# A moved wait and result rows in 4 KB pieces in an eight-stage vision kernel

## The chip, the cores and the metric

The kernel runs on one core of a Trainium2 chip. Its time is that of one execution on the device, in microseconds. The time before is the median of three runs. One further execution was profiled; all durations, starts and waits below are from that one. Engines are named as in the profile: PE (TensorE matrix products, with PEld for its weight loads), DVE (VectorE), ACT (ScalarE), POOL (GpSimd) and SP (SyncE, which here only issues transfers).

## What is computed

The reference runs four blocks over an input of 4 images, 128 channels and 32 x 32 pixels, that is 4096 tokens of 128 numbers. Each block adds a token mixer and then a feed-forward part to the residual. The part that the change touches is this (cut; the top two experts of eight serve each token):

```python
x = x + _L0_conv_ref(_ln_c(x), ...)                 # stage 0: deformable convolution
t = t + _L0_ffn_ref(_ln_t(t), router_w, w1, w2, w3) # stage 1: gated experts, top 2 of 8
x = x + _L1_conv_ref(_ln_c(x), ...)                 # stage 2: mask
t = t + _L1_ffn_ref(...)                            # stage 3: experts, all of them computed
x = x + _L2_conv_ref(...)                           # stage 4: linear attention
t = t + _L2_ffn_ref(...)                            # stage 5: experts, all of them computed
x = x + _L3_conv_ref(...)                           # stage 6: clusters (normalised features, soft assignment)
t = t + _L3_ffn_ref(...)                            # stage 7: experts, top 2 of 8

def _L3_ffn_ref(x, Wg, bg, W1, b1, W2, b2):
    gate_logits = xf @ Wg + bg
    top_w, top_i = jax.lax.top_k(gate_logits, TOP_K)
    top_w = jax.nn.softmax(top_w, axis=-1)
    ...
    for e in range(E):
        h = jax.nn.gelu(xf @ W1[e] + b1[e], approximate=False)
        out = out + w_dense[:, e:e + 1] * (h @ W2[e] + b2[e])
```

## The kernel before

The residual `xT` (128 channels by 4096 tokens) stays on chip and is handled in eight chunks of 512 tokens (`NCH` chunks of `CH`). Every engine runs its own written order of instructions; semaphores join them. A helper `step` makes DVE wait for the instruction that it has just issued.

Stages 1 and 7 are sparse: each of the 4096 tokens goes to two experts, and the 8192 pairs (token, choice) are sorted by expert into 71 tiles of 128 rows (`NST`). DVE computes for each tile position a number `listed_i` in `index_sparse_dve`. Its low bits give the row of the token in DRAM (`x_rows`, index 0, for the gather), the whole gives the row of the result (`y_rows`, index 1, for the scatter). A tile that is not full has numbers past the end, which the scatter leaves out. Then DVE computes the experts' numbers (`ids_dve`), the token weights (`weights_dve`) and enters the tile loop. In that loop POOL gathers 128 rows of 512 bytes (L993, ring of 12 buffers), PE turns them and multiplies, ACT and DVE apply the curve, and POOL scatters the 128 result rows to `y_rows` (L998, ring of four buffers). POOL's order is twelve gathers, then scatter and gather by turns, and at last scatters alone.

At the end of stages 1 and 7 comes the combine. `y_rows` holds all first choices in token order and then all second choices. For each chunk SP issues two loads of 256 KB, one for each choice (`combine_sync`, L1019); on chip a partition holds four tokens of each, so a load consists of 512 pieces of 512 bytes. There is room for four chunks (`COMBINE_RING`), and from the fifth on SP waits until PE has turned the chunk four before it (`summed`). ACT weights the first choice (`weigh_act`, L1029; in stage 1 DVE does it for every other chunk, L1060), POOL weights the second (`combine_pool`, L1044), DVE adds the two (`pair_dve`, L1062), PE turns the sum back to channels (`turn_sum_pe`, L1051), and DVE adds it to the residual (`add_sum_dve`, L1066). In stage 1 the same loops also hold the normalisation for stage 2 (L228, L241, L245, L250, L254, L285), and the load of the mask factor follows on SP (L2258). In stage 7 SP writes each finished chunk out (L2282), behind the loads in its order.

Stage 6 begins with a normalisation too (`norm6_act`, `norm6_dve`). PE takes the mean off (L228), ACT squares (L245), PE averages the squares (L241), and ACT takes the logarithm (L250). A second logarithm and exponential give the length of each token's vector; the exponential (`length_exp`, L1913) needs a constant, `c6.raised`. DVE sets eight columns of ones (L1930) and that constant (L1931) after its last add of stage 5, and ACT waits for it ahead of its first square:

```python
nc.scalar.preload_act_table_set(LN_EXP)
act.wait_ge(c6.ones, 1)
square_act(act, 6, 0)
```

Of the kernel before, what the change touches and what calls it, by code (L numbers as in the profile page):

```python
# [14 lines left out]
I32 = mybir.dt.int32  # L15
# [9 lines left out]
CH = 512  # L25
# [30 lines left out]
GATHER_RING, SCATTER_RING, COMBINE_RING = 12, 4, 4  # L56
# [42 lines left out]
def metaformer(nc, a, out, first=0, last=8):  # L99
    ctx = ExitStack()  # L100
    with ctx:
# [637 lines left out]
        def yin(m):  # L739

            home = flat[:] if m.s == 7 else xpad_flat[:, 0:N]
            return home.rearrange("p (r k t c) -> p r k t c", r=COMBINE_RING, k=2, t=TPC)
# [98 lines left out]
        def index_sparse_dve(dve, m, step):  # L841
# [7 lines left out]
            nc.vector.tensor_single_scalar(t_.index[:, 1].bitcast(I32), t_.listed_i[:], SKIP - 1, ALU.bitwise_and).then_inc(t_.index_ready.sem, 1)  # L849
# [161 lines left out]
        def combine_sync(sp, m):  # L1011
            for v in range(SCATTER_RING):
                sp.wait_ge(*t_.scattered[v].at(16 * (m.r + 1) * ring_uses(NST, SCATTER_RING, v)))
            for i in range(NCH):
                if i >= COMBINE_RING:
                    sp.wait_ge(*t_.summed.at(m.r * NCH + i - COMBINE_RING + 1))
                for k in range(2):
                    src = m.y_rows[k * N + i * CH:k * N + (i + 1) * CH].rearrange("(t p) c -> p t c", p=TILE)
                    sp.dma_start(yin(m)[:, i % COMBINE_RING, k], src).then_inc(t_.y_in[i % COMBINE_RING].sem, 16)  # L1019

        def y_landed(eng, m, i):
            eng.wait_ge(*t_.y_in[i % COMBINE_RING].at(32 * (m.r * (NCH // COMBINE_RING) + i // COMBINE_RING + 1)))

        def weigh_act(act, m, i):

            y_landed(act, m, i)
            for t in range(TPC):
                y0 = yin(m)[:, i % COMBINE_RING, 0, t, :]
# [11 lines left out]
        def combine_pool(pool, m):  # L1040
            for i in range(NCH):
                y_landed(pool, m, i)
                y1 = yin(m)[:, i % COMBINE_RING, 1]
                nc.gpsimd.tensor_tensor(y1, y1, weight[:, 2, i * TPC:(i + 1) * TPC].unsqueeze(2).to_broadcast([TILE, TPC, C]), ALU.mult).then_inc(t_.scaled1.sem, 1)  # L1044

        def turn_sum_pe(pe, m, i):
# [3 lines left out]
            for t in range(TPC):  # L1050
                mm = nc.tensor.transpose(ps[6 + i % 2][:, t * TILE:(t + 1) * TILE], yin(m)[:, i % COMBINE_RING, 0, t, :], ident[:])  # L1051
            mm.then_inc(t_.summed.sem, 1)

        def pair_dve(dve, m, i, step):
            y0, y1 = (yin(m)[:, i % COMBINE_RING, k] for k in range(2))
# [71 lines left out]
        def sparse_dve(dve, m, step):  # L1127
# [3 lines left out]
            ids_dve(dve, m, step)  # L1131
            weights_dve(dve, m, step)
# [292 lines left out]
        t_.y_in = [Signal(x_in[b], 16 if b else 0) for b in range(COMBINE_RING)]  # L1425
# [477 lines left out]
        def norm6_act(act):  # L1903
# [6 lines left out]
            def length_exp(i):  # L1910
                nr = silu[:, i % 2]
                act.wait_ge(c6.len_log, i + 1)
                nc.scalar.activation(nr, nr, ACT.Exp, scale=-0.5, bias=c6.raised[:, 0:1]).then_inc(c6.len_ready, 1)  # L1913

            nc.scalar.preload_act_table_set(LN_EXP)
            act.wait_ge(c6.ones, 1)
# [563 lines left out]
```

## Time and profile before

| | us |
|---|---|
| median of three runs | 1462.39 |
| lowest and highest of the three | 1461.63, 1468.63 |
| the profiled execution | 1467.34 |
| its span, first to last instruction | 1465.5 |
| PE busy | 1136.0 |
| DVE busy | 823.5 |
| ACT busy | 725.2 |
| POOL busy | 595.1 |

The busy times are sums over eight stages with different limits, so they say where engines work, not what sets the end. For that the profile has a chain: from the last instruction back, at each step, to what released it. Starts are counted from the start of the span.

### The profile page before, as it was taken

How to read it: one execution, taken by the hardware profiler on the slowest of the kernel's cores; microseconds unless marked ns; L12 is line 12 of the kernel's file. 1: busy time of each engine (PE TensorE's matmuls, PEld its weight loads, DVE VectorE, ACT ScalarE, POOL GpSimd, SP SyncE). 2: the span in 40 equal slices, each digit the busy share in tenths (PEclk: the TensorE clock that was granted, in tenths of full speed). 3: DMA queues.
4: the chain of work that ended last, by engine and by line, in shares of the span. 5: the costliest groups of instructions: out<-in, count | busy, mean ns of one | idle time of the engine just before them, and what ended most of it. 6: DMA issues, size and time to landing. Idle time of an engine off the chain costs nothing. (4 is left out here: it accounts for less than half of the span.)

```text
span 1465.5 us, 19423 instructions
## 1 busy us (share of the span) xinstructions
PE 1136.0 (78%) x5427; PEld 742.8 (51%) x5427; DVE 823.5 (56%) x1982; ACT 725.2 (49%) x1555; POOL 595.1 (41%) x605
## 2 busy tenths in 40 slices
PE   7466667655574999977589988699996886899993
PEld 2354455444443877653345535355552445576662
DVE  2797776778757322227668845555566227443333
ACT  5454433333354444437344466666667255455453
POOL 4777777777501777761000000100001000677773
PEclk9688777866676999998789999799999897899996
DMA  7778778769602111127498600020001102111115
GB/s 212 221 231 279 233 242 277 225 208 293 188 8 61 53 49 51 50 76 210 129 170 166 128 1 0 25 92 0 1 1 72 58 1 58 44 50 51 52 49 176
DMA packets 118069, 164.61 MB, mean 112 GB/s; under 512 B 23764, under 2 KB 81256, under 8 KB 117485
## 3 DMA queue, kind: packets, MB, share of 16 engines
q0 software_dynamic: 32128, 93.24, 20.6%
q1 hardware_dynamic: 85551, 69.60, 17.9%
q8 instruction: 51, 0.84, 0.2%
q14 instruction: 51, 0.42, 0.1%
q10 hardware_dynamic: 288, 0.52, 0.1%
HBM read 143.68 MB, written 20.54 MB: 112 GB/s over the span
## 5 line engine op out<-in xcount | busy, mean ns | idle before, releaser
L2402 POOL DMA_INDIRECT arena<-quad_table,index x256 | 251.1, 981 | 88.1 <-issue 74.3
L2128 DVE SCALAR_TENSOR_TENSOR spare<-arena,corner,spare 128x128 f32<-128x128 f32 x768 | 225.8, 348 | 74.7 <-ACT spare L1681 67.7
L993 POOL DMA_INDIRECT arena<-x_rows,sparse_index x142 | 137.7, 969 | 228.7 <-DVE sparse_index L849 186.0
L869 PE MATMUL bank<-wbig,arena 128*128 x426 | 171.3, 512 | 0.0
L998 POOL DMA_INDIRECT y_rows<-scaled,sparse_index x142 | 143.3, 1009 | 48.8 <-issue 38.9
L1577 PE MATMUL bank<-hid,deform_w 128*128 128x128 f32 x558 | 111.5, 383 | 42.9 <-ACT hid L1691 42.9
L1681 ACT ACTIVATE spare<-arena,corner 128x128 f32<-128x128 f32 x256 | 85.2, 394 | 114.3 <-DMA arena<-quad_table,index 92.0
L886 PE MATMUL bank<-wbig,hid 128*128 (+1 forms) x994 | 134.9, 276 | 0.0
L1571 PE MATMUL bank<-ident,spare 128*128 128x128 f32 x279 | 56.2, 331 | 96.9 <-DVE spare L2128 96.5
L1577 PEld LDWEIGHTS bank<-hid,deform_w 128*128 128x128 f32 x558 | 104.0, 288 | 53.2 <-ACT hid L1691 53.2
L886 PEld LDWEIGHTS bank<-wbig,hid 128*128 128x128 f32 (+1 forms) x994 | 122.7, 192 | 0.2 <-issue 0.2
L615 PE MATMUL bank<-hid_r,quad_r 128*128 128x512 f32 x128 | 101.2, 791 | 6.6 <-DVE flat_r L644 6.6
L1217 POOL MEMSET xpad<- 128x4624 f32 x1 | 4.0, 3952 | 246.2 <-DVE xT L1891 246.2
L1571 PEld LDWEIGHTS bank<-ident,spare 128*128 128x128 f32 x279 | 35.5, 164 | 118.7 <-DVE spare L2128 89.0
L1433 POOL COPY xpad<-hid 128x512 f32<-128x512 f32 x8 | 4.9, 617 | 206.8 <-DVE hid L1945 205.5
L693 DVE TENSOR_TENSOR xT<-xT,scaled 128x512 f32<-128x512 f32 x128 | 87.2, 681 | 0.2
L926 ACT ACTIVATE hid<-silu 128x512 f32<-128x512 f32 x71 | 44.7, 630 | 85.0 <-DVE silu L957 85.0
L685 DVE SCALAR_TENSOR_TENSOR scaled<-bank,moe_bo,arena 128x512 f32<-128x512 f32 x64 | 48.1, 752 | 68.6 <-PE bank L1161 61.4
L877 PE MATMUL bank<-ident,hid 128*128 128x128 f32 x497 | 80.7, 279 | 6.7 <-DVE hid L952 3.5
L932 ACT COPY hid<-bank 128x384 f32<-128x384 f32 (+1 forms) x142 | 74.4, 524 | 15.4 <-PE bank L877 15.2
L228 PE MATMUL bank<-xT,centre 128*128 128x512 f32 x112 | 63.6, 669 | 23.2 <-DVE flat L285 7.3
L869 PEld LDWEIGHTS bank<-wbig,arena 128*128 128x128 f32 x426 | 71.9, 196 | 15.8 <-issue 2.4
(337 smaller groups left out, 2237.9 us busy)
## 6 DMA issues: line engine op xcount, KB each, us to landing
arena<-gates_dram SPq DMA_DIRECT2D x5, 2048.0 KB, 14.1
arena<-gates_dram SPq DMA_DIRECT2D x5, 1280.0 KB, 13.6
wbig<-_L_conv_embedding_inputs SPq DMA_DIRECT2D x16, 392.0 KB, 6.4
quad_table<-rowmaj SPq DMA_DIRECT2D x16, 256.0 KB, 4.6
arena<-quad_table,index POOLq DMA_INDIRECT x256, 3.8
x_rows<-rowmaj SPq DMA_DIRECT2D x16, 256.0 KB, 2.4
xpad<-y_rows SPq DMA_DIRECT2D x16, 256.0 KB, 3.4
flat<-y_rows SPq DMA_DIRECT2D x16, 256.0 KB, 3.8
```

Source lines behind the costliest of these rows:

```text
L615: nc.tensor.matmul(bank, high, x_high(i), start=True, stop=False)
L693: nc.vector.tensor_tensor(xi, xi, scaled[:, q % 2], ALU.add).then_inc(added[m.s], 1)
L869: mm = nc.tensor.matmul(ps[1 + 2 * part + j % 2][:, 0:wide], t_.x[:, j % 2], wbig[:, at], start=True, stop=True)
L877: mm = nc.tensor.transpose(ps[5][:, n * TILE:(n + 1) * TILE], t_.hid[:, j % 2, n * TILE:(n + 1) * TILE], ident[:])
L886: mm = nc.tensor.matmul(ps[6 + j % 2][:, 0:C], t_.hidT[0:hn, j % 2, n * TILE:(n + 1) * TILE], w2, start=n == 0, stop=n == M - 1)
L993: nc.gpsimd.indirect_dma_start(out=t_.xin[:, j % GATHER_RING], out_offset=None, in_=m.x_rows, in_offset=row).then_inc(t_.gathered[j % GATH ...
L998: nc.gpsimd.indirect_dma_start(out=m.y_rows, out_offset=row, in_=t_.y[:, j % SCATTER_RING], in_offset=None, bounds_check=2 * N - 1, oob_is ...
L1571: mm = nc.tensor.transpose(ps[TR[k // 4]][:, (k % 4) * TILE:(k % 4 + 1) * TILE], d.sample[:, u, k, :], ident[:])
L1577: mm = nc.tensor.matmul(ps[YB][:, 0:TILE], d.w[:, k, :], d.sampleT[:, u, k, :], start=k == 0, stop=k == TAPS - 1)
L1681: ins = nc.scalar.activation(d.sample[:, u, k, :], quads(u, k)[:, 0:C], ACT.Copy, scale=d.corner[:, 0, at:at + 1])
L2128: ins = nc.vector.scalar_tensor_tensor(dst, src, w, dst, ALU.mult, ALU.add)
L2402: nc.gpsimd.indirect_dma_start(out=quads(u, k), out_offset=None, in_=d.table[t // IT], in_offset=row).then_inc(d.gathered[u][k // 3], 16)
```

## The change

There are two edits. The first moves ACT's wait for the constant from the head of stage 6 into `length_exp`, just ahead of its use.

The second lays the result rows out anew. In `y_rows` a chunk of 512 tokens now has 1024 rows in a block: by partition, then choice, then the four tokens of the partition. A partition's eight rows lie together, so one load of 512 KB a chunk takes 128 pieces of 4 KB. The room on chip is eight chunks: the upper half of `arena` is added, and each chunk has a semaphore of its own. SP's wait for `summed` is gone. The scatter's index has to follow: `home_dve` moves the bits of `listed_i` into the new places with eleven instructions in place of one, each waiting for the one before, between `ids_dve` and `weights_dve`. The arithmetic on the rows stays.

```diff
-GATHER_RING, SCATTER_RING, COMBINE_RING = 12, 4, 4
+GATHER_RING, SCATTER_RING = 12, 4
...
-        def yin(m):
-
-            home = flat[:] if m.s == 7 else xpad_flat[:, 0:N]
-            return home.rearrange("p (r k t c) -> p r k t c", r=COMBINE_RING, k=2, t=TPC)
+        def yin(m, i):
+
+            home = arena[:, N:2 * N] if i >= NCH // 2 else flat[:] if m.s == 7 else xpad_flat[:, 0:N]
+            return home.rearrange("p (r k t c) -> p r k t c", r=NCH // 2, k=2, t=TPC)[:, i % (NCH // 2)]
...
-            nc.vector.tensor_single_scalar(t_.index[:, 1].bitcast(I32), t_.listed_i[:], SKIP - 1, ALU.bitwise_and).then_inc(t_.index_ready.sem, 1)
+
+        def home_dve(dve, m, step):
+
+            at, part = t_.index[:, 1].bitcast(I32), t_.listed[:].bitcast(I32)
+
+            def bits(dst, mask, by, left):
+                step(nc.vector.tensor_single_scalar(dst, t_.listed_i[:], mask, ALU.bitwise_and))
+                return nc.vector.tensor_single_scalar(dst, dst, by, ALU.logical_shift_left if left else ALU.logical_shift_right)
+
+            step(bits(at, SKIP // 2 + NCH * CH - CH, 1, True))
+            for n, (mask, by, left) in enumerate(((TILE - 1, 3, True), (N, 10, False), (TPC * TILE - TILE, 7, False))):
+                step(bits(part, mask, by, left))
+                ins = nc.vector.tensor_tensor(at, at, part, ALU.bitwise_or)
+                if n < 2:
+                    step(ins)
+            ins.then_inc(t_.index_ready.sem, 1)
...
             for i in range(NCH):
-                if i >= COMBINE_RING:
-                    sp.wait_ge(*t_.summed.at(m.r * NCH + i - COMBINE_RING + 1))
-                for k in range(2):
-                    src = m.y_rows[k * N + i * CH:k * N + (i + 1) * CH].rearrange("(t p) c -> p t c", p=TILE)
-                    sp.dma_start(yin(m)[:, i % COMBINE_RING, k], src).then_inc(t_.y_in[i % COMBINE_RING].sem, 16)
+                src = m.y_rows[i * 2 * CH:(i + 1) * 2 * CH].rearrange("(p k t) c -> p k t c", k=2, t=TPC)
+                sp.dma_start(yin(m, i), src).then_inc(t_.y_in[i].sem, 16)
...
             ids_dve(dve, m, step)
+            home_dve(dve, m, step)
             weights_dve(dve, m, step)
...
             def length_exp(i):
                 nr = silu[:, i % 2]
                 act.wait_ge(c6.len_log, i + 1)
+                act.wait_ge(c6.ones, 1)
                 nc.scalar.activation(nr, nr, ACT.Exp, scale=-0.5, bias=c6.raised[:, 0:1]).then_inc(c6.len_ready, 1)
 
             nc.scalar.preload_act_table_set(LN_EXP)
-            act.wait_ge(c6.ones, 1)
             square_act(act, 6, 0)
```

## Rows read from the trace of the kernel before

**Rows 1.** The head of the profile page.

```profile
span 1465.5 us, 19423 instructions
```

**Rows 2.** The chain at the head of stage 6: start, us, what.

```profile
1108.62 0.02 DVE vlad_raised L1931
```

**Rows 3.** Timeline there: start, us, engine, line, operation, out<-in, [idle before <-releaser].

```profile
1104.83 1.28 ACT L1915 ACT_TABLE_LOAD   x1
...
1105.83 1.88 PE L228 MATMUL bank<-xT,centre 128*128 128x512 f32 x4
...
1108.66 1.09 ACT L245 ACTIVATE squares<-bank 128x512 f32<-128x512 f32 x2 [2.55 <-DVE vlad_raised L1931]
...
1110.47 0.69 ACT L250 ACTIVATE rstd<-bank,eps 128x512 f32<-128x512 f32 x1 [0.73 <-PE bank L241]
```

**Rows 4.** The chain at the end of stage 7.

```profile
1438.08 0.36 SPq L1019
```

**Rows 5.** Stage 7's combine by windows; transfer rates from 1440 to 1462 in 40 bins.

```profile
1441.71:1456.12 14.41, 7.25 (x27) 4.85 (x28) 8.43 (x13) 8.95 (x28) 7.83 (x7) 0.50 0.97 281
...
GB/s 297 312 237 228 291 322 335 288 297 322 278 292 277 288 216 127 212 317 322 170 267 338 291 214 172 244 348 397 402 399 402 413 399 298 104 156 369 15 350 104
```

**Rows 6.** Groups by line, 1437 to 1466: busy, mean ns, idle before, releasers.

```profile
L1029 ACT ACTIVATE flat<-flat,weight 128x128 f32<-128x128 f32 x32 | 10.2, 391 | 14.1 <-DMA flat<-y_rows 14.1
...
L1062 DVE TENSOR_TENSOR flat<-flat 128x512 f32<-128x512 f32 x8 | 5.5, 693 | 14.2 <-ACT flat L1029 13.8 <-POOL flat L1044 0.4
```

**Rows 7.** Groups by line, 653 to 690, stage 1's combine.

```profile
L1062 DVE TENSOR_TENSOR xpad<-xpad 128x512 f32<-128x512 f32 x8 | 8.5, 1058 | 8.8 <-ACT xpad L1029 8.6
```

**Rows 8.** Timeline of stage 1, index to first scatter.

```profile
466.41 0.20 DVE L848 TENSOR_SCALAR sparse_index<-sparse_listed_i 128x71 int32<-128x71 int32 x1
...
469.88 0.94 POOL L993 DMA_INDIRECT arena<-x_rows,sparse_index  x1 [0.30 <-issue]
...
474.68 0.51 DVE L952 TENSOR_TENSOR hid<-silu,bank 128x341 f32<-128x341 f32 x1 [3.67 <-ACT silu L921]
...
482.35 1.01 POOL L998 DMA_INDIRECT y_rows<-scaled,sparse_index  x1 [0.30 <-DVE scaled L966]
```

**Rows 9.** Timeline of stage 7, index to first tile.

```profile
1248.92 1.04 POOL L993 DMA_INDIRECT arena<-x_rows,sparse_index  x1 [112.19 <-DVE sparse_index L849]
...
1255.81 0.69 DVE L957 TENSOR_TENSOR silu<-bank,xpad 128x512 f32<-128x512 f32 x1 [4.92 <-PE bank L869]
```

**Rows 10.** POOL's groups by line, 467 to 653.

```profile
L998 POOL DMA_INDIRECT y_rows<-scaled,sparse_index x71 | 71.7, 1010 | 22.7 <-issue 19.7 <-DVE scaled L966 3.0
```

**Rows 11.** Who waited for `y_rows` (us, times), and its transfers' landing.

```profile
  DVE scaled L966: 80.0, 46
...
DMA to landing us min/median/max: 2.1/2.3/5.6
```

**Rows 12.** Timeline of stage 7's combine.

```profile
1441.71 1.28 ACT L1029 ACTIVATE flat<-flat,weight 128x128 f32<-128x128 f32 x4 [8.63 <-DMA flat<-y_rows]
...
1447.95 1.23 POOL L1044 TENSOR_TENSOR flat<-flat,weight 128x512 f32<-128x512 f32 x1 [0.59 <-DMA flat<-y_rows]
...
1456.12 1.28 ACT L1029 ACTIVATE flat<-flat,weight 128x128 f32<-128x128 f32 x4 [1.38 <-DMA flat<-y_rows]
...
1457.43 0.69 DVE L1062 TENSOR_TENSOR flat<-flat 128x512 f32<-128x512 f32 x1 [1.34 <-ACT flat L1029]
```

**Rows 13.** Timeline of stage 1's combine.

```profile
656.77 1.03 POOL L1044 TENSOR_TENSOR xpad<-xpad,weight 128x512 f32<-128x512 f32 x1 [4.87 <-DMA xpad<-y_rows]
...
660.85 1.26 POOL L1044 TENSOR_TENSOR xpad<-xpad,weight 128x512 f32<-128x512 f32 x1 [0.78 <-DMA xpad<-y_rows]
661.24 1.41 DVE L1062 TENSOR_TENSOR xpad<-xpad 128x512 f32<-128x512 f32 x1
...
670.94 0.89 DVE L1062 TENSOR_TENSOR xpad<-xpad 128x512 f32<-128x512 f32 x1 [0.21 <-ACT xpad L1029]
...
673.90 1.44 DVE L1062 TENSOR_TENSOR xpad<-xpad 128x512 f32<-128x512 f32 x1
```

More of the change, by code:

```diff
@@ L1014, in combine_sync @@
             for i in range(NCH):
-                if i >= COMBINE_RING:
-                    sp.wait_ge(*t_.summed.at(m.r * NCH + i - COMBINE_RING + 1))
-                for k in range(2):
-                    src = m.y_rows[k * N + i * CH:k * N + (i + 1) * CH].rearrange("(t p) c -> p t c", p=TILE)
-                    sp.dma_start(yin(m)[:, i % COMBINE_RING, k], src).then_inc(t_.y_in[i % COMBINE_RING].sem, 16)
+                src = m.y_rows[i * 2 * CH:(i + 1) * 2 * CH].rearrange("(p k t) c -> p k t c", k=2, t=TPC)
+                sp.dma_start(yin(m, i), src).then_inc(t_.y_in[i].sem, 16)
         def y_landed(eng, m, i):
-            eng.wait_ge(*t_.y_in[i % COMBINE_RING].at(32 * (m.r * (NCH // COMBINE_RING) + i // COMBINE_RING + 1)))
+            eng.wait_ge(*t_.y_in[i].at(16 * (m.r + 1)))
         def weigh_act(act, m, i):
@@ L1027, in weigh_act @@
             for t in range(TPC):
-                y0 = yin(m)[:, i % COMBINE_RING, 0, t, :]
+                y0 = yin(m, i)[:, 0, t, :]
                 ins = nc.scalar.activation(y0, y0, ACT.Copy, scale=weight[:, 3, i * TPC + t:i * TPC + t + 1])
@@ L1042, in combine_pool @@
                 y_landed(pool, m, i)
-                y1 = yin(m)[:, i % COMBINE_RING, 1]
+                y1 = yin(m, i)[:, 1]
                 nc.gpsimd.tensor_tensor(y1, y1, weight[:, 2, i * TPC:(i + 1) * TPC].unsqueeze(2).to_broadcast([TILE, TPC, C]), ALU.mult).then_inc(t_.scaled1.sem, 1)
@@ L1050, in turn_sum_pe @@
             for t in range(TPC):
-                mm = nc.tensor.transpose(ps[6 + i % 2][:, t * TILE:(t + 1) * TILE], yin(m)[:, i % COMBINE_RING, 0, t, :], ident[:])
+                mm = nc.tensor.transpose(ps[6 + i % 2][:, t * TILE:(t + 1) * TILE], yin(m, i)[:, 0, t, :], ident[:])
             mm.then_inc(t_.summed.sem, 1)
         def pair_dve(dve, m, i, step):
-            y0, y1 = (yin(m)[:, i % COMBINE_RING, k] for k in range(2))
+            y0, y1 = (yin(m, i)[:, k] for k in range(2))
             if by_act(m, i):
@@ L1424, in metaformer @@
         t_.scattered = [Signal(sem(f"scattered{u}"), 0) for u in range(SCATTER_RING)]
-        t_.y_in = [Signal(x_in[b], 16 if b else 0) for b in range(COMBINE_RING)]
+        t_.y_in = [Signal(x_in[b], 16 if b else 0) for b in range(B)]
+        t_.y_in += [Signal(load_sem[n], 16 * len(loads[n])) for n in ("conv0_w", "conv0", "const", "centre")]
         def fill_pool(pool, v, ready):
```

## The prediction

> **What bounds the kernel.** I read the page first, for the span of 1465.5 us [rows 1]; the profiled execution took 1467.34 us, so 1.84 us lie around the span. No engine is the bound throughout, so each edit has to be priced where it acts, from the chain of waits and the timeline there. There are four places: the head of stage 6, the result loads and sums ("combine") at the end of stages 1 and 7, and the index arithmetic ahead of the tile loops of stages 1 and 7.
>
> At the head of stage 6 the chain goes from DVE's last residual add over nine memsets to the constant at L1931, and only then to ACT's first square [rows 2]. The reader is to see that ACT had been idle 2.55 us when the square starts at 1108.66, with its own table load long over, and that PE had run the centring products (L228) since 1105.83 [rows 3].
>
> At the end of stage 7 the chain alternates between SP's issues at L1019, from 1438.08 on [rows 4], and landings of `flat<-y_rows`. From the first chunk to the last the DMA engines are 0.97 busy and move 281 GB/s; while mostly result rows are written out, in pieces of 2 KB, the bins of the finer view reach 397 to 413 GB/s [rows 5]. So the loads are limited by the throughput of 512-byte pieces. ACT's weighting (L1029) waits 14.1 us for landings, and DVE's pair sum (L1062) 13.8 us for ACT [rows 6].
>
> In stage 1 the same loads are woven into the norm of the next stage. There DVE's pair waits 8.8 us before its eight runs, not 14.2, yet is busy 8.5 us, not 5.5 [rows 6, 7]: the sums go round by themselves, DVE pair, PE turn, DVE add, with the loads ahead of them and the pairs lengthened.
>
> **The wait on the constant.** It goes from ACT's head to `length_exp`. Without it the first square waits for its centring product. PE's 1.88 us row from 1105.83 holds four passes for two chunks [rows 3]; the passes are 0.43 us apart, the row's start to its end less the 0.59 of the last, divided by three. So the first product ends at 1105.83 + 0.43 + 0.59 = 1106.85 and the second at 1107.71. ACT's table load ends at 1106.11, before both. The first square runs 1106.89 to 1107.49; the first variance product (L241) follows the second centring product in PE's order, so it starts at about 1107.7, not 1109.31. That moves ACT's first logarithm (L250) from 1110.47 to about 1108.85: **1.6 us**. The ends are 0, if some wait I have not seen takes its place, and 1.81, the whole of 1108.66 - 1106.85. The memsets are covered: DVE ends them at 1108.64 [rows 2], and its next work is the maximum behind L250, later than that. The moved wait is met by then, as `length_exp` comes after the logarithm. What follows in stage 6 hangs on this chain, so the gain goes through; SP's load behind the last add is not touched.
>
> **The index.** L849 goes; eleven dependent instructions on the same 128x71 integers come, behind the ids and ahead of the weights. L848, L849's like, takes 0.20 [rows 8]; with an estimated 0.03 of waiting behind each that is 11 x 0.23 = 2.5 us. Queued behind them on DVE are the weights and the first `hidden_out` of the tiles. DVE sits idle 3.67 us before that in stage 1 and 4.92 us in stage 7 [rows 8, 9], so 2.5 us vanish there; beyond 3.67 each further microsecond would count. POOL needs the new index for its first scatter at 482.35 [rows 8], some 10 us after it would be ready. The gathers wait on L848 alone. Cost **0**, with up to 2 x 1.6 us as the bad end (below).
>
> POOL sets the pace of the tile loops: of its idle time before scatters, 19.7 us of 22.7 in stage 1 is gaps between its own instructions [rows 10]. So a delay of the gathers would count in full. During the weights of stage 1, with DVE busy, POOL's gathers stay at 0.94 us behind gaps of 0.30 [rows 8]; I take that no such delay comes.
>
> **The rows in 4 KB pieces, stage 7.** Sixteen loads of 256 KB become eight of 512 KB, and none waits for a sum. The first load's start, 1438.08, stays, and I leave the first landing at 1441.71 (bounds 0.4 us either way: half as many issues, but twice the bytes in the one). Landings before: 1441.71 to 1456.12 [rows 12], 2.06 us apart. At 400 GB/s a chunk of 524 KB takes 1.31 us, at 281 GB/s 1.87 us. The last lands at 1450.9 by the one and at 1454.8 by the other. No row shows a load in 4 KB pieces by itself; 400 is nearest, since the written pieces of 2 KB are the nearest in size. Then compute is next: ACT needs 1.28 us a chunk, and POOL and DVE hinder each other. A POOL multiply alone is 1.03 us [rows 13], but 1.23 where it meets DVE's pair [rows 12], and in stage 1 a pair that meets a multiply takes up to 1.44 us against 0.69 [rows 12, 13]; the one at 661.24 ends at 662.65, 0.54 after the multiply from 660.85. So the two take turns: 1.04 + 0.55 and two short gaps, 1.65 us a chunk. The last pair then ends at 1441.71 + 1.35 + 7 x 1.65 + 0.69 = 1455.3, where before it ended at 1457.43 + 0.69 = 1458.12: **2.8 us**. The turn, the last add and the output behind it stay. Bounds: landing at 281 GB/s without turns gives 1454.8 + 1.32 + 0.69 = 1456.8, a gain of 1.3; 400 GB/s without turns gives 1452.9, a gain of 5.2.
>
> **The same in stage 1.** The landings are not what the adds wait for, so only the meetings of POOL and DVE shift. Five of the eight pairs are lengthened; together the eight take 8.5 us, 8 x 0.69 = 5.52 less meetings, so the meetings cost 2.95 us [rows 7]. With all multiplies done by about 668.4 (656.77, seven landings of 1.4 us, one multiply and the turns), the two late ones, 0.89 and 1.44 against 0.69 [rows 13], give back 0.95, and when I lay out multiplies, pairs, turns and adds chunk by chunk from 656.77 with these durations, the fourth add comes about 0.4 us sooner: **1.4 us** at the last add. Bounds: none is blocked, +2.95; or the first four pairs and two weightings are each blocked for 0.9, 5.4 in place of 2.0, which leaves 0.95 - 3.4 = -2.4. The mask factor is loaded right behind, now sooner, and is used only after the norm.
>
> **Sum.** 1.6 + 2.8 + 1.4 = 5.8 us: 1467.34 becomes about 1461.5. The median of the three runs shown, 1462.39, is 4.95 below the profiled execution; the same gain on it gives 1456.6 us, 0.40% less. Half a per cent (7.3 us) is about what a measurement of this kernel can tell from no change, so the likeliest outcome counts as the same.
>
> **Rivals.**
> *Larger gain, 1452.5 us:* multiplies and pairs don't take turns steadily, because ACT's weighting ends just before the next landing. Then stage 7 gives 5.2, stage 1 up to 2.95, and with 1.6 the sum is 9.8. For it: before, DVE waited for POOL 0.4 us only in stage 7 [rows 6]. Against it: the landings were 2.06 us apart then. Chance 0.27.
>
> *The index arithmetic holds up POOL, 1459.8 us:* eight of the new instructions are of L848's kind. If each stopped POOL's gathers for its 0.20 us, 1.6 us would be lost in each of two POOL-paced stages, 3.2 in all, and 5.8 becomes 2.6. For it: the first gather of stage 7 takes 1.04 us rather than 0.94 [rows 9]. Against it: the even gathers of stage 1. The Trainium skill has the rule for this (SBUF — State Buffer, "SBUF: two separate sides"): while DVE runs an operation in a two-port mode, GpSimd can't write descriptors for its transfers. By that rule the sum would be 2.6; the gathers of stage 1 do not show it. Chance 0.13.
>
> *Pieces are not faster, 1459.5 us:* the last landing by 281 GB/s, stage 1 at 0: 1.6 + 1.3 = 2.9. Against it: the 397 to 413 GB/s. Chance 0.10.
>
> *Slower, scatters land late, about 1475 us:* each scatter now writes 512-byte rows 4 KB apart by partition, which no row shows. A slot of the ring of four is reused after 4 x 2.6 = 10.4 us in the steady part (a scatter, a gather and their gaps, [rows 8]); 1.0 of issue, 2.3 of landing (median, [rows 11]) and 0.3 of DVE copy leave 6.8 us spare. So landing decides only beyond 9.1 us; then each further microsecond costs 59 / 4 = 15 us a stage, while below that only the last scatter of each stage counts. At 9.3 us: 2 x 3 + 2 x 7.2 = 20, less 5.8, is 14 us slower; 1462.4 + 14 = 1476. For it: DVE already waits on scatters 80.0 us in 46 cases [rows 11]; these are waits for the ring ahead of need. Chance 0.06.
>
> My forecast has 0.44. The likeliest case alone is 1454.5 to 1458.5. The range reaches to the larger gain and to both small ones, 1451.5 to 1462. Faster by over 0.5%: the larger gain and a third of the upper side of the forecast, 0.36. Slower 0.07. The same takes 0.57.
>
> **What would show it.** At the head of stage 6 L245 starts right behind L228, under 1107; if it waits on something new, step one is wrong. DVE's idle time before the first `hidden_out` falls by about 2.5 us to 1.2 and 2.4, and POOL's first gathers stay 1.25 apart. In both combines the first and last landing (L1029, L1044) lie about 10 us apart, not 14 to 17, L1044 no longer waits long, and L1062 in stage 7 shows 1.2 to 1.4 us instead of 0.69; if it stays 0.69 the larger gain is right. L1019's issues follow each other with no wait. Scatter landings stay near 2.3 us. The prediction is wrong if the landings stay 1.8 us apart, or if the tile loops change their length.

## The result

| | kernel before | changed kernel |
|---|---|---|
| median time, us | 1464.64 (1460.53 to 1470.04, 22 runs) | 1460.56 (1453.64 to 1465.12, 22 runs) |
| ratio to before, 95% interval | 1 | 0.9968 (0.9956 to 0.998) |
| span of the profiled execution, us | 1465.5 [rows 1] | 1460.4 |

The change takes 0.32% off, 4.7 us, with an interval from 2.9 to 6.4 us. That is within the half per cent which the prediction called the same; by its interval it is a small gain. The forecast ratio was 1456.6 / 1462.39 = 0.9960.

The time is not made up as the prediction had it, though. The table cuts the span at the starts of events that every kernel here has: the index (DVE's first sparse_index), the first result load, the last add, ACT's table load at the head of stage 6 and its first logarithm there. The last column is a second execution of the changed kernel, run as an experiment (below). All in us.

| stretch | before | changed | forecast of the difference | changed, second execution |
|---|---|---|---|---|
| stage 1, index to first result load | 186.74 | 186.44 | 0 | 186.27 |
| stage 1, first load to last add | 28.04 | 29.40 | -1.4 | 27.87 |
| last add to the head of stage 6 | 423.64 | 429.87 | 0 | 427.46 |
| head of stage 6, table load to first logarithm | 5.64 | 3.87 | -1.6 | 3.87 |
| first logarithm to the index of stage 7 | 137.44 | 135.15 | 0 | 134.44 |
| stage 7, index to first result load | 190.17 | 189.80 | 0 | 189.73 |
| stage 7, first load to last add | 21.25 | 17.48 | -2.8 | 17.65 |
| last add to the end of the span | 6.2 | 5.4 | 0 | 5.4 |

Five stretches moved otherwise than forecast: both combines, both stretches between the last add of stage 1 and the index of stage 7 that no edit touches, and the end. The places of the edits, and stage 3, are read first in the profile of the changed kernel; the experiments follow.

**Head of stage 6.** Timeline of the changed kernel; it answers to [rows 3].

```profile
1108.75 1.28 ACT L1930 ACT_TABLE_LOAD   x1
...
1109.75 1.88 PE L228 MATMUL bank<-xT,centre 128*128 128x512 f32 x4
...
1110.80 0.60 ACT L245 ACTIVATE squares<-bank 128x512 f32<-128x512 f32 x1 [0.77 <-PE bank L228]
...
1111.46 1.12 PE L241 MATMUL bank<-squares,mean 128*128 128x512 f32 x2
...
1112.49 0.06 DVE L1945 MEMSET vlad_raised<- 128x1 f32 x1
1112.62 0.69 ACT L250 ACTIVATE rstd<-bank,eps 128x512 f32<-128x512 f32 x1 [0.36 <-PE bank L241]
```

The square waits 0.77 us for its centring product and for nothing else. The constant is ready at 1112.55, 1.75 us after the square has begun, and nobody waits for it. The stretch is 1.77 us shorter.

**The index.** Timeline of the changed kernel in stages 1 and 7; it answers to [rows 8, 9].

```profile
463.04 0.20 DVE L848 TENSOR_SCALAR sparse_index<-sparse_listed_i 128x71 int32<-128x71 int32 x1
...
465.12 0.20 DVE L855 TENSOR_SCALAR sparse_index<-sparse_listed_i 128x71 int32<-128x71 int32 x1
...
465.81 0.41 DVE L856 TENSOR_SCALAR sparse_listed<-sparse_listed 128x71 int32<-128x71 int32 x1
...
467.73 0.28 DVE L861 TENSOR_TENSOR sparse_index<-sparse_index,sparse_listed 128x71 int32<-128x71 int32 x1
...
471.31 0.51 DVE L967 TENSOR_TENSOR hid<-silu,bank 128x341 f32<-128x341 f32 x1 [0.81 <-ACT silu L936]
...
1255.67 0.69 DVE L972 TENSOR_TENSOR silu<-bank,xpad 128x512 f32<-128x512 f32 x1 [2.36 <-PE bank L884]
```

DVE's idle time before its first tile falls from 3.67 to 0.81 us and from 4.92 to 2.36, and the tile starts as long after the index as before (8.27 and 7.90 us in both kernels).

**Stage 7's combine.** Timeline of the changed kernel, then its transfer rates from 1437.5 to 1452 in 40 bins; they answer to [rows 4 to 6, 12].

```profile
1437.57 1.76 SPq L1031 DMA_DIRECT2D flat<-y_rows  x4
1439.37 2.06 SPq L1031 DMA_DIRECT2D arena<-y_rows  x4
...
1441.15 1.03 POOL L1056 TENSOR_TENSOR flat<-flat,weight 128x512 f32<-128x512 f32 x1 [4.81 <-DMA flat<-y_rows]
1442.39 1.03 POOL L1056 TENSOR_TENSOR flat<-flat,weight 128x512 f32<-128x512 f32 x1 [0.20 <-DMA flat<-y_rows]
...
1443.64 2.67 POOL L1056 TENSOR_TENSOR flat<-flat,weight 128x512 f32<-128x512 f32 x2 [0.22 <-DMA flat<-y_rows]
...
1446.28 5.83 POOL L1056 TENSOR_TENSOR arena<-arena,weight 128x512 f32<-128x512 f32 x4
1446.78 0.67 DVE L1078 TENSOR_TENSOR xT<-xT,bank 128x512 f32<-128x512 f32 x1
...
1447.38 0.93 DVE L1074 TENSOR_TENSOR flat<-flat 128x512 f32<-128x512 f32 x1
1448.23 0.67 DVE L1078 TENSOR_TENSOR xT<-xT,bank 128x512 f32<-128x512 f32 x1
...
1448.83 0.92 DVE L1074 TENSOR_TENSOR arena<-arena 128x512 f32<-128x512 f32 x1
...
1455.05 0.69 DVE L1078 TENSOR_TENSOR xT<-xT,bank 128x512 f32<-128x512 f32 x1 [0.51 <-PE bank L1063]
```

```profile
GB/s 0 0 68 192 249 169 362 441 429 395 429 396 373 429 418 384 452 418 396 429 418 418 429 418 407 430 395 373 271 249 350 362 395 356 412 390 424 390 412 367
```

SP issues all eight loads in 4 us with no wait. POOL finds a new chunk 1.24 and 1.25 us after the last, where before the landings lay 2.06 us apart, and from 1440.0 to 1447.6, while chunks come in, every bin of the rate lies at 373 to 452 GB/s, where the mean over the combine was 281. From 1444 on neither POOL nor DVE waits for a transfer: POOL's last four multiplies take 1.46 us each, one behind the other, and DVE's pair comes every 1.45 us.

**Stage 1's combine.** Timeline of its beginning in the changed kernel, then the whole of it as a window (busy us of PE, PEld, DVE, ACT and POOL with counts; granted clock, DMA share, GB/s); they answer to [rows 7, 13].

```profile
654.04 0.69 DVE L1074 TENSOR_TENSOR xpad<-xpad 128x512 f32<-128x512 f32 x1 [7.94 <-ACT xpad L1041]
654.11 1.52 POOL L1056 TENSOR_TENSOR xpad<-xpad,weight 128x512 f32<-128x512 f32 x1 [0.29 <-DMA xpad<-y_rows]
...
656.32 1.04 POOL L1056 TENSOR_TENSOR xpad<-xpad,weight 128x512 f32<-128x512 f32 x1 [0.69 <-DMA xpad<-y_rows]
656.55 1.36 DVE L1072 TENSOR_TENSOR xpad<-xpad,weight 128x512 f32<-128x512 f32 x1
...
657.60 1.21 POOL L1056 TENSOR_TENSOR xpad<-xpad,weight 128x512 f32<-128x512 f32 x1 [0.23 <-DMA xpad<-y_rows]
657.95 1.41 DVE L1074 TENSOR_TENSOR xpad<-xpad 128x512 f32<-128x512 f32 x1
...
662.02 1.91 PE L228 MATMUL bank<-xT,centre 128*128 128x512 f32 x2
...
664.81 0.69 DVE L1078 TENSOR_TENSOR xT<-xT,bank 128x512 f32<-128x512 f32 x1 [2.96 <-PE bank L1063]
```

```profile
649.48:678.88 29.40, 21.39 (x59) 9.20 (x60) 17.06 (x25) 15.53 (x35) 9.51 (x8) 0.74 0.54 215
```

The multiplies now come early, as forecast, and the late pairs are free (0.69 us each). But the early ones meet DVE's first weighting, which takes 1.36 us in place of 0.68, and the pair behind it, 1.41. PE meanwhile waits, at the lower of its two clocks (a granted clock of 0.50, that is 1.2 GHz, until 15.1 us after the first load; two centring passes take 1.91 us, at the high clock 1.09), and the third add waits 2.96 us for a turn. The kernel before, over its 28.04 us, has a granted clock of 0.82; here it is 0.74.

**Stage 3's expert loop.** It lies far from any edit: eight experts are computed for each of eight chunks, and DVE multiplies by gates that SP loads from memory as broadcasts. The longest stretch between two table loads of ACT frames it, 733.99 to 844.65 before, 734.78 to 847.83 in the changed kernel. The transfer view of that stretch in the kernel before, the queue (packets, MB, share of 16 engines) and the large loads (count, size, median us to landing):

```profile
q1 hardware_dynamic: 13642, 16.82, 78.7%
...
arena<-gates_dram SPq DMA_DIRECT2D x4, 2048.0 KB, 14.4
```

The same view of the changed kernel:

```profile
q1 hardware_dynamic: 13642, 16.82, 59.9%
...
arena<-gates_dram SPq DMA_DIRECT2D x4, 2048.0 KB, 15.0
```

The number of packets and the bytes are the same, the packets take less time in all, and still the large loads land later; DVE waits 11.3 us for them in the list of waits, where it was 10.2, and the loop is 2.4 us longer. One execution could not have told this from chance; the experiments below do. Of the 6.2 us in the table's third row another 3.1 lie just ahead of the loop, where ten microseconds have a granted clock of 0.67 against 1.00 before; the second execution has 1.00 there too, and not the 3.1 us.

### The profile page after: what moved, and what is told of

Read it like the earlier page. It is cut to its first block and busy times, and to the rows that moved or that the text cites. A ratio compares the mean times of both kernels' runs of the same rounds, so it can differ in the third digit from the quotient of the medians.

```text
span 1460.4 us, 19432 instructions
## 1 busy us (share of the span) xinstructions
PE 1142.4 (78%) x5425; PEld 750.5 (51%) x5427; DVE 828.8 (57%) x2002; ACT 724.6 (50%) x1555; POOL 595.9 (41%) x605
```

## The experiments

All were timed beside the kernel before; ratios are to it, with a 95% interval. The theory at their outset: the moved wait gives 1.8 us and the larger pieces 3.8 us in stage 7, and stage 1 loses because multiplies that come early lengthen DVE's operations. The rivals: the loss is a matter of PE's clock, or of PE's order, or of the one execution.

**The moved wait alone.** On the kernel before:

```diff
+                act.wait_ge(c6.ones, 1)
                 nc.scalar.activation(nr, nr, ACT.Exp, scale=-0.5, bias=c6.raised[:, 0:1]).then_inc(c6.len_ready, 1)
...
-            act.wait_ge(c6.ones, 1)
             square_act(act, 6, 0)
```

> The kernel before with the moved wait alone: length_exp waits for the constant, ACT's head of stage 6 does not. Theory of the prediction: the stretch from ACT's table load to its first logarithm (L250) in stage 6 falls from 5.64 us to about 3.9, as in the changed kernel, so the whole gains 1.6 to 1.8 us; both combines keep their old lengths, about 28.0 us from first load to last add in stage 1 and 21.3 in stage 7. Rival: something else that waits takes the wait's place when the rest of the change is absent, and the stretch stays at 5 us or more, gain 0 to 0.6.

Ratio 0.9978 (0.9963 to 0.9993). The head of stage 6 takes 3.87 us, the combines 28.28 and 21.88. So the 1.77 us belong to the moved wait alone. The rest of stage 6, first logarithm to the index of stage 7, is 134.65 us here and between 134.41 and 135.28 in all thirteen profiles that have the moved wait, against 137.44 in the one profile of before. Whether these 2.2 to 3 us come from the earlier start (PE's clock falls at other places of that stretch) or from the one execution isn't settled: the measured gain of this kernel, 3.2 us with an interval from 1.0 to 5.4, holds both 1.8 and 4.6.

**Stage 1 as before.** On the changed kernel, for stage 1 alone (in part; the homes of the chunks and the waits for the loads go back too):

```diff
+            if m.s == 1:
+                nc.vector.tensor_single_scalar(at, t_.listed_i[:], SKIP - 1, ALU.bitwise_and).then_inc(t_.index_ready.sem, 1)
+                return
...
+                if m.s == 1:
+                    if i >= NCH // 2:
+                        sp.wait_ge(*t_.summed.at(m.r * NCH + i - NCH // 2 + 1))
+                    for k in range(2):
+                        src = m.y_rows[k * N + i * CH:k * N + (i + 1) * CH].rearrange("(t p) c -> p t c", p=TILE)
+                        sp.dma_start(yin(m, i)[:, k], src).then_inc(t_.y_in[i % (NCH // 2)].sem, 16)
+                    continue
```

> The changed kernel, but stage 1 has the old rows of 512 bytes, the old index operation, and its ring of four chunks; stage 7 and stage 6 keep the change. Theory that the loss of 1.36 us in stage 1's combine comes from the early landings: the stretch from first load to last add in stage 1 returns from 29.4 to about 28.0 us, and the whole is 1.1 to 1.4 us faster than the changed kernel. Rival, that the loss was this one execution's low TensorE clock: the stretch stays between 29 and 30 us if the clock is low as long as in the changed kernel's profile, and nothing is gained. Stage 7's combine keeps about 17.5 us in either case.

Ratio 0.9942 (0.9921 to 0.9962), the lowest of all. Stage 1's combine takes 28.53 us, stage 7's 17.60. Against the changed kernel that is 0.26% or 3.8 us less, more than the 0.9 us of the combine. The larger part is in stage 3's loop, 110.93 us, from the same view as above:

```profile
q1 hardware_dynamic: 13642, 16.82, 76.7%
...
arena<-gates_dram SPq DMA_DIRECT2D x4, 2048.0 KB, 14.3
```

Loop length, share and landing are those of before. The intervals of the two ratios still overlap between 0.9956 and 0.9962, so the timing alone would leave some doubt that this version beats the changed kernel; the stretches agree with it.

**Small pieces, eight chunks in flight.** On the changed kernel, in both stages (in part; the wait for a chunk counts both of its loads):

```diff
+            nc.vector.tensor_single_scalar(at, t_.listed_i[:], SKIP - 1, ALU.bitwise_and).then_inc(t_.index_ready.sem, 1)
+            return
...
-                src = m.y_rows[i * 2 * CH:(i + 1) * 2 * CH].rearrange("(p k t) c -> p k t c", k=2, t=TPC)
-                sp.dma_start(yin(m, i), src).then_inc(t_.y_in[i].sem, 16)
+                for k in range(2):
+                    src = m.y_rows[k * N + i * CH:k * N + (i + 1) * CH].rearrange("(t p) c -> p t c", p=TILE)
+                    sp.dma_start(yin(m, i)[:, k], src).then_inc(t_.y_in[i].sem, 16)
```

> The changed kernel with the old layout of the result rows (two loads of 512-byte pieces for each chunk, the one old index operation) but with eight chunks in flight and no wait for the ring. Theory of the prediction, that the loads of stage 7 are bound by the throughput of small pieces: chunks land 1.8 to 2.1 us apart, the stretch from first load to last add in stage 7 is 19.5 to 21.3 us against 17.5 with large pieces and 21.3 before. Rival, that the ring's wait was the bound: landings 1.3 us apart and a stretch of about 17.5 us. In both, DVE's idle time before the first hidden_out returns to about 3.7 us in stage 1 and 4.9 in stage 7, and the tile loops keep their lengths.

Ratio 0.997 (0.9948 to 0.9992). Stage 7's combine takes 20.13 us: 1.1 to 1.8 less than with the ring (21.25, and 21.88 with the moved wait alone), 2.6 more than with large pieces. Its rates from 1437.2 to 1456 in 40 bins:

```profile
GB/s 0 0 44 200 335 317 279 224 236 279 292 308 316 297 272 312 324 319 305 284 295 296 292 291 292 291 290 291 288 291 291 288 297 337 370 392 418 405 410 384
```

With sixteen loads queued and no wait the rate stands near 290 GB/s (224 to 335); it passes 390 only in the last bins, which are output. So the layout, with its larger pieces, is the larger part of the gain, as the prediction had it, and the ring's wait the smaller. Half as many loads come with the larger pieces, and no run parts the two. In stage 1 the combine takes 28.06 us. DVE's idle time is 3.83 us again, and the tile loops keep their lengths. Stage 3's loop takes 112.10 us with a share of 76.8%, much nearer to before, although this kernel has the changed kernel's homes for the chunks, its semaphores and eight chunks in flight. These are thus not what slows stage 3.

**POOL's multiplies left out of stage 1.** The second choice enters the sum unweighted there; only the times are read.

```diff
+                if m.s == 1:
+                    pool.sem_inc(t_.scaled1.sem, 1)
+                    continue
                 nc.gpsimd.tensor_tensor(y1, y1, weight[:, 2, i * TPC:(i + 1) * TPC].unsqueeze(2).to_broadcast([TILE, TPC, C]), ALU.mult).then_inc(t_.scaled1.sem, 1)
```

> The changed kernel without the weighting of the second choice by POOL in stage 1 (the second choice enters the sum unweighted there); the rest is unchanged. Theory that DVE's and POOL's operations lengthen each other on early landings: DVE's first two weightings (L1072) fall from 1.36 to 0.7 us and its pairs (L1074) from 1.4 to 0.9 or 0.7, and the stretch from first load to last add in stage 1 falls from 29.4 us to 26 to 28. Rival, that the low TensorE clock sets that stretch: the first adds still wait for PE's turn (L1063) and the stretch stays at 28.5 to 29.5 us although DVE's operations are short.

Ratio 0.9955 (0.9936 to 0.9974). The combine takes 27.55 us and every pair and weighting of it 0.68 or 0.69. The theory's lengthened operations are gone, and with them 1.85 us of the 29.40. PE's clock stays low until 11.5 us after the first load rather than 15.1; PE is kept waiting less.

**PE kept busy ahead of the combines.** On the changed kernel, with 48 transposes; `warm_pe` is called first in `combine_pe` and in `combine_norm_pe`:

```diff
+        def warm_pe():
+            for _ in range(48):
+                nc.tensor.transpose(ps[5][:, 0:TILE], ident[:], ident[:])
...
+            warm_pe()
```

> The changed kernel with 48 more PE transposes of a constant into a bank that is free there, ahead of the first turn of both combines, so that PE stays busy while it would wait for the first landing. Theory that the low granted clock after PE's idle stretch lengthens stage 1's combine beside the collisions: the clock stays at 1.00 until the first turn or falls later, the turns (L1063) take 0.66 us from the start, centring and variance (L228, L241) 1.0 to 1.1, and the stretch from first load to last add falls from 29.4 us to 26 to 27.5 in stage 1, and by 0.3 to 0.5 in stage 7, where only the last turn stands on the path; the whole gains 2 to 3 us. Rival, that DVE's pairs alone set the first adds: the clock is high but the stretch stays at 28.5 us or more, and the whole gains under 1 us.

Ratio 0.9964 (0.9951 to 0.9976). The combine takes 27.60 us, but not for the reason expected. The transposes end 0.6 us after the first load, PE idles until the first turn, and the granted clock is 0.50 by then. What differs is the phase: POOL's third multiply starts 7.42 us after the first load, not 6.84, just behind DVE's weighting (7.13) rather than ahead of it, and the weighting takes 0.68. Less than a microsecond in a start decides who is blocked.

**PE's order.** On the changed kernel:

```diff
+                if k < NCH:
+                    turn_sum_pe(pe, m, k)
                 if k:
                     take_mean_off(pe, m.s + 1, k - 1)
-                if k < NCH:
-                    turn_sum_pe(pe, m, k)
```

> The changed kernel with PE's order in stage 1's combine changed: the turn of a chunk stands ahead of the centring of the chunk before it. Theory that the order amplifies the late start (a turn that is ready waits for a centring that is not): the first four adds come 1 to 2 us sooner (fourth add 18.1 us after the first load now) and the stretch falls from 29.4 to about 28 us. Rival, that PE's work per chunk (2.8 us at the high clock) or the pairs set the pace: the stretch changes by less than 0.5 us, or grows, since centring comes later and DVE's and ACT's part of the norm with it.

Ratio 1.0041 (1.0027 to 1.0056), and a combine of 37.11 us. The theory is refuted; the rival allowed that it grows, but not by 7.7 us. Timeline of its beginning:

```profile
657.38 1.41 DVE L1074 TENSOR_TENSOR xpad<-xpad 128x512 f32<-128x512 f32 x1
...
658.85 1.11 PE L1063 MATMUL bank<-ident,xpad 128*128 128x128 f32 x4 [3.40 <-DVE xpad L1074]
659.76 1.92 PE L228 MATMUL bank<-xT,centre 128*128 128x512 f32 x2
...
661.71 0.60 ACT L245 ACTIVATE squares<-bank 128x512 f32<-128x512 f32 x1 [8.15 <-PE bank L228]
...
663.50 0.69 DVE L1074 TENSOR_TENSOR xpad<-xpad 128x512 f32<-128x512 f32 x1 [2.81 <-ACT xpad L1041]
```

The centring of a chunk now stands behind the turn of the next, so it waits for DVE's pair; ACT's square waits for the centring, ACT's next weighting stands behind the square, and DVE's next pair waits for that. The ring of waits goes round all three engines for each pair of chunks. The order in the kernel is the one that breaks this ring; it isn't the cause of the loss.

**The multiplies spread, without and with the transposes.** In the first, on the changed kernel; the second has the 48 transposes too.

```diff
                 y_landed(pool, m, i)
+                if m.s == 1 and i >= 2:
+                    pool.wait_ge(*t_.summed.at(m.r * NCH + i - 1))
```

> The changed kernel, all work kept, in which POOL's multiply of chunk i in stage 1 also waits for the turn of chunk i-2, so that the multiplies are spread over the combine instead of all falling on its first 14 us. Theory that the early multiplies meeting DVE's first weighting and pairs cost the 1.4 us: the first weighting (L1072) takes 0.7 us again, the fourth add comes at about 16 to 17 us after the first load rather than 18.1, and the stretch from first load to last add is 27.5 to 28.3 us against 29.4. Rival, that the low clock or PE's order cost it: the stretch stays at 29 us or more.

> Both at once: PE's additional transposes ahead of both combines, and POOL's multiplies of stage 1 spread by the wait for the turn of chunk i-2. If collisions and the low clock both lengthen stage 1's combine and are separate, the stretch from first load to last add is 25 to 26.5 us, less than with either alone, and the whole is 3 to 4 us faster than the changed kernel. If either one of them is the whole of the cause, or PE's 2.8 us per chunk is the bound by then, it equals the better of the two within 0.4 us.

Ratios 0.9949 (0.9927 to 0.997) and 0.9961 (0.9946 to 0.9977); combines of 28.43 and 29.43 us. In the first the first weighting is free (0.68), the fourth add comes at 17.19 rather than 18.09 us, and both the stretch and that add come 0.1 to 0.2 us above what was expected. In the second DVE's very first pair meets POOL's second multiply and takes 1.58 us, which this wait doesn't prevent, and the clock has fallen before the first turn as in the run above. Whether the two causes are separate was left open by it.

**The changed kernel once more.**

> The changed kernel once more, unaltered: a second execution of its profile. It tells how much of stage 1's 29.4 us belongs to the change and how much to the one execution. If the loss belongs to the change, the stretch from first load to last add is 29 to 29.8 us again, with the first weighting (L1072) lengthened to about 1.4 us. If it hangs on where POOL's multiplies happen to fall against DVE's operations, which tenths of a microsecond decide, the stretch lies anywhere between 27.6 (as with the additional transposes, where the first weighting took 0.68) and 29.4. Stage 7's stretch is 17.4 to 17.8 us either way.

Ratio 0.9969 (0.9949 to 0.9988), the same as the first time. Stage 7's combine takes 17.65 us. Stage 1's takes 27.87, with a granted clock of 0.82 (0.74 in the first execution):

```profile
652.96:680.83 27.87, 19.63 (x59) 8.45 (x60) 17.86 (x25) 15.63 (x35) 9.70 (x8) 0.82 0.58 227
```

DVE's first weighting took 0.68 this time; a later pair took 1.58. So the 29.40 was one end of a spread. Three executions with this combine took 29.40, 27.87 and 28.22 (the last from the doubled index, below), 28.5 on average; three with the old one took 28.04, 28.28 and 28.53, 28.3 on average. In stage 1 the change neither gains nor loses anything that these runs can tell. Against 28.5 the run without multiplies gains 0.9 us, not 1.85.

**Longer transposes, without and with multiplies held behind pairs.** 96 in place of 48 in `warm_pe`; in the second also:

```diff
                 y_landed(pool, m, i)
+                if m.s == 1 and i >= 1:
+                    pool.wait_ge(*t_.paired.at(m.r * NCH + i))
```

> The changed kernel with 96 additional PE transposes ahead of both combines instead of 48, so that they end about 5 us after the first load rather than 0.6 us after it, close to the first turn. Theory that the low clock costs time: the granted clock stays at 1.00 through the combine, the turns take 0.66 us and centring and variance about 1.1 from the first chunk on, and the stretch is 25.5 to 27 us in stage 1. Rival, that DVE's pairs set the first adds: the clock is high, the stretch is 27.6 us or more. Stage 7 gains at most 0.5 us, with one turn on the path.

> The 96 transposes, and POOL's multiply of chunk i in stage 1 (from the second on) waits for DVE's pair of chunk i-1, so that it runs beside DVE's add, which reads a bank, and not beside a pair or a weighting. If collisions and clock are separate causes, no pair or weighting is lengthened beyond 1.1 us and the stretch in stage 1 is 25 to 26 us, 0.5 to 1.5 less than with the transposes alone. If PE's work per chunk (2.8 us) is the bound once the clock is high, it equals that with the transposes alone within 0.4 us.

Ratios 0.9974 (0.9958 to 0.9991) and 0.9973 (0.9958 to 0.9989). The combine of stage 1 as one window, 96 transposes alone and then with the multiplies held:

```profile
652.14:679.84 27.70, 24.43 (x110) 13.47 (x108) 16.67 (x24) 15.49 (x35) 10.04 (x8) 0.94 0.57 227
```

```profile
651.04:676.76 25.72, 23.22 (x112) 13.04 (x111) 15.76 (x24) 15.50 (x35) 8.31 (x8) 1.00 0.62 245
```

With the transposes alone the clock is 1.00 until PE runs out of work: a pair takes 1.41 us beside a multiply, PE idles, and the clock falls to 0.50 nine microseconds after the first load. With the multiplies behind the pairs as well, each runs beside DVE's add, no operation is lengthened, the clock is 1.00 throughout, and the stretch is 2.0 us shorter. These two traces show collision and clock as one cause in two steps: a blocked pair leaves PE idle (0.92 us before the second turn, 0.20 with the multiplies held), and the clock falls behind it. It is one execution of each, and 2.0 us stands against a spread of 1.5 between executions of one kernel. In the second PE's 2.8 us per chunk is the bound (the last adds come 2.76 and 2.90 us apart).

Against the changed kernel the whole doesn't gain by it. The first load of stage 1 comes 3.2 to 3.6 us after POOL's last scatter in all four kernels with transposes, 2.24 in the ten without, which takes back 1 us; with 96 of them stage 7's combine takes 18.76 and 18.85, since the second chunk there lands 1.2 us late; and stage 3's loop takes 115.08 and 115.40. Why those landings come later beside the transposes wasn't tried.

**The index arithmetic twice.**

```diff
+            for again in range(2):
+                step(bits(at, SKIP // 2 + NCH * CH - CH, 1, True))
...
```

> The changed kernel with the eleven index instructions done twice. By the prediction's account the index work is covered as long as DVE is idle before the first hidden_out: 0.81 us are left of that in stage 1 and 2.36 in stage 7, another 2.6 us of instructions uses them up, so the first hidden_out of stage 1 comes about 1.9 us later after the index (10.1 us rather than 8.3), that of stage 7 about 0.3 us. If DVE's start sets the loop's end, the stretch from the index to the first result load grows by about 1.9 us in stage 1 (188 us) and the whole by 2. Rival: POOL's gathers and scatters pace the loop and have more slack than the start shows; the stretches stay at 186.2 to 187.3 and about 189.8 us.

Ratio 0.9961 (0.9942 to 0.9979). Timeline: POOL's gathers of stage 1 beside the arithmetic, and DVE's first tile there.

```profile
471.48 0.94 POOL L1009 DMA_INDIRECT arena<-x_rows,sparse_index  x1 [0.30 <-issue]
472.72 0.94 POOL L1009 DMA_INDIRECT arena<-x_rows,sparse_index  x1 [0.30 <-issue]
```

```profile
473.25 0.43 DVE L856 TENSOR_SCALAR sparse_listed<-sparse_listed 128x71 int32<-128x71 int32 x1
...
476.31 0.86 DVE L968 TENSOR_TENSOR hid<-silu,bank 128x341 f32<-128x341 f32 x2
```

The first tile starts 10.80 us after the index rather than 8.27 or 8.56 in the two executions of the changed kernel, and DVE no longer waits before it; in stage 7 it is 9.39 rather than 7.90 or 8.51. The loop of stage 1 takes 187.16 us, where the other kernels without transposes take 186.22 to 187.02, and that of stage 7 takes 191.19, where all others take 189.63 to 190.74. So the cover of the prediction was real, and here it is used up. Of a delay beyond it, 0.1 to 0.9 of some 2.4 us count in stage 1, where the rival's figure holds, so the prediction's "beyond 3.67 each further microsecond would count" is too strict there. In stage 7 it is 0.5 to 1.6 of some 1.2; the whole shows none of it. The gathers don't feel it: the 0.43 us instruction above ends at 473.68, right behind the gather that ends at 473.66.

**What stage 3 says over all runs.** Loop length by the layout of stage 1's result rows, fourteen profiles:

| rows of stage 1 | profiles | loop, us | share of the queue | 2048 KB load lands after, us |
|---|---|---|---|---|
| 512-byte pieces, 16 loads (before, moved wait alone, stage 1 as before, small pieces) | 4 | 110.66, 111.31, 110.93, 112.10 | 75 to 79% | 14.3 to 14.4 |
| 4 KB pieces, 8 loads (all others) | 10 | 113.05 to 116.44, mean 114.66 | 57 to 70% | 14.9 to 15.4 |

The two groups don't overlap in any column. Nor is it the chip: the kernel without multiplies, of the second group, has 114.53 us on the chip on which three of the first were run. The change of stage 1 costs about 3.4 us two stages later. The views show that the same packets spend less time on the engines while the loads land later, as if the load were spread less evenly over the sixteen; no view parts the engines, and no run here varies the number of loads and the layout separately. How the one brings about the other stays open.

## Why the prediction held in sum, and where it didn't

**The moved wait** is right in mechanism and nearly in size: 1.77 us against 1.6. The variance product starts 1.71 us after the centring row's start, not 1.88. The moved wait alone reproduces it.

**The index** is right: cost 0, DVE's idle time 0.81 and 2.36 us where 1.2 and 2.4 were forecast. The eleven instructions took 2.9 us in stage 1, not 2.5, as one takes 0.41 rather than 0.20 and the joining ones 0.23 to 0.28. The rival that they hold up POOL falls: beside twice the arithmetic each gather still takes 0.94 us behind a gap of 0.30. By the rule of the Trainium skill (SBUF — State Buffer, "SBUF: two separate sides") whichever of GpSimd and a DVE operation in a two-port mode starts first has their shared port pair and the other waits. Here DVE's instruction is the one that is lengthened, ending with the gather, and the rule's case of a gather that can't write its descriptors is not seen.

**The pieces in stage 7** are right in mechanism, too small in size. The landings are 1.25 us apart where 1.31 was forecast, and the kernel with small pieces shows that this, not the ring, is most of it. The term that was mis-sized is the turn of POOL and DVE: 1.65 us a chunk forecast, 1.45 measured. DVE's add runs beside the multiply at no cost (0.67), there are no gaps between POOL's multiplies, and the pair adds 0.42 to the multiply's 1.04, not 0.55. The lengthened pair shows 0.93 us, between the 0.69 and the 1.2 to 1.4 that were to tell the cases apart. The stretch gives 3.8 us, not 2.8. Another 0.8 us come after the last add, which the prediction left standing. Outputs land sooner, in 2.4 us (median) rather than 4.0, but that doesn't explain it: with the moved wait alone the last output lands 2.01 us after its issue, in the changed kernel 2.03, and the one still ends 6.2 us after the last add, the other 5.4. The end is short in every kernel whose stage 7 has the large pieces; why stays open. The Trainium skill (DMA: Bandwidth & Descriptors, "Why small descriptors are slow (HBM only)") names about 3 cycles for each packet beside 32 bytes a cycle. Worked out from that, an estimate, 512-byte pieces would be 1.16 times as slow as 4 KB ones (19 / 16 over 131 / 128); measured are landings 1.76 us apart after the second chunk with small pieces against 1.25, a factor of 1.4, so the measurement decides for the larger effect.

**The pieces in stage 1** are the step that failed: 1.4 us were forecast as a gain, and on average over three executions each way the stretch is the same to 0.2 us. The step laid out multiplies, pairs, turns and adds chunk by chunk from one start. The late pairs did come free, as it said. But which of the early operations is blocked hangs on a few tenths of a microsecond, executions of this kernel spread from 27.87 to 29.40 us, and a block early on can have a second cost that the layout lacked: PE idles and runs at its low clock for longer. The run with the multiplies held and PE busy, 25.72 us, has neither part.

**The sum had no term for stage 3.** "The prediction is wrong if ... the tile loops change their length", it said, and the tile loops didn't; another loop did, by some 3.4 us, and took back most of what stage 7 gave. With the rest of stage 6 on the other side (2 to 3 us shorter, not settled), the moved wait, the rest of stage 6, stage 7's combine and the end, less stage 1's combine and stage 3, come to 1.8 + 2.6 + 3.8 + 0.8 - 0.2 - 3.4 = 5.4 us, within the measured 2.9 to 6.4. That the total came near the forecast is thus in part luck: terms that were left out, or were too large or too small, cancel.

**The other rivals.** The scatters did not land late: the last one took 2.09 us, the median landing is 2.3 as before, and the longest 4.4, far from the 9.1 at which landing was to decide. The pieces were faster. Of the larger gain stage 7 reached 3.8 of 5.2 us, by another way: turns were taken, only quicker ones.

## What to carry to other kernels

Price a transfer that is faster by what its consumers then do to each other: two engines whose operations block one another take turns, here at 1.45 us a chunk where the multiply alone takes 1.04 and the pair alone 0.69, and on which of them goes first a layout on paper can be off by more than the term is worth, so such a term deserves its bounds and no sign. When PE waits on the loser, try to hold the other engine's work behind it with a wait that costs nothing, rather than letting everything run as early as it can; here the stretch was shortest so, though the whole kernel did not gain. After a change of loads, look at the transfers of later stages as well, and take several executions before a stretch of a microsecond or two is believed.

## What the runs showed that was not expected

- Broadcast loads of 2048 KB in stage 3 land after 14.9 to 15.4 us when stage 1, some 70 us earlier, has loaded its rows in eight loads of 4 KB a partition, and after 14.3 to 14.4 with sixteen loads of 512-byte pieces, at equal packets and bytes.
- With sixteen loads queued 512-byte pieces stay near 290 GB/s; 4 KB pieces reach 373 to 452.
- With PE work that touches nothing but a free bank, landings came later: 3.2 to 3.6 us from the last scatter to the first load in stage 1, against 2.24, in four kernels of four. In stage 7 it stayed at 2.22.
